# A gated graph layer on one core: one PSUM bank per tile's sum, an earlier second chunk, weights on two queues, norm steps on GpSimd

**Trace summary.** The page is one execution under the profiler, slowest core; times in us unless marked ns, Lnnn a source line. Parts: engine busy times, 40 slices in busy tenths (PEclk is TensorE's granted clock), DMA queues, the critical chain, the costliest instruction groups (busy, mean ns, idle before and its releaser), DMA issues.

```text
span 915.7 us, 11883 instructions
## 1 busy us (share of the span) xinstructions
PE 871.9 (95%) x3292; PEld 609.0 (67%) x3292; DVE 780.9 (85%) x705; ACT 552.3 (60%) x581; POOL 778.7 (85%) x296
## 2 busy tenths in 40 slices
PE   3689999999999999999999999999999999999994
PEld 1357676767677676767767676676777667677772
DVE  2767898997989889798988979888897989899782
ACT  1255675656566665656656565765666576566672
POOL 3469888898988989898898989889898988989891
PEclk9999999999999999999999999999999999999997
DMA  9999999999999999989999998999999999999920
GB/s 253 294 325 325 317 326 322 316 319 343 284 354 330 308 320 317 343 286 359 318 314 320 314 343 291 361 320 308 323 307 343 300 348 324 308 337 335 344 75 23
DMA packets 151734, 281.59 MB, mean 308 GB/s; under 512 B 5031, under 2 KB 18734, under 8 KB 151726
## 3 DMA queue, kind: packets, MB, share of 16 engines
q1 hardware_dynamic: 78862, 145.18, 49.5%
q10 hardware_dynamic: 72864, 136.32, 45.0%
HBM read 277.29 MB, written 4.19 MB: 307 GB/s over the span
## 4 chain that ended last, share of the span: by engine, by line
PE 59%; DVE 14%; POOL 12%; issue 6%; DMA 5%; SPq 2%; ACT 1%; DVEq 1%; POOLq 0%; ACTq 0%
POOL low L577 12%; PE ps_a L631 11%; PE ps_a L637 9%; PE ps_a L636 9%; DVE turned L319 9%; PE ps_a L647 8%; DMA raw<-in_adj 5%; PE ps_b L647 5%; PE ps_b L631 3%; PE ps_b L636 2%; PE ps_b L637 2%; DVE low L326 2%; PE ps_m L687 2%; DVE stats L377 1%; SPq L213 1%
## 5 line engine op out<-in xcount | busy, mean ns | idle before, releaser
L577 POOL TENSOR_TENSOR low<-turned,high 128x1536 fp32r<-128x1536 f32 (+1 forms) x256 | 752.5, 2957 | 101.0 <-ACT high L469 48.8
L319 DVE STREAM_TRANSPOSE turned<-raw 128x2048 f32<-128x2048 f32 x256 | 579.6, 2288 | 96.1 <-DMA raw<-in_adj 94.2
L469 ACT ACTIVATE high<-turned 128x1536 fp32r<-128x1536 f32 x256 | 379.7, 1489 | 312.0 <-DVE turned L319 110.5
L636 PE MATMUL ps_a<-high,x_low 128*128 128x512 f32 x384 | 201.2, 524 | 0.9 <-ACT high L469 0.9
L636 PE MATMUL ps_b<-high,x_low 128*128 128x512 f32 x384 | 198.5, 517 | 0.1
L637 PE MATMUL ps_a<-high,x_high 128*128 128x512 f32 x384 | 151.5, 394 | 0.0
L637 PE MATMUL ps_b<-high,x_high 128*128 128x512 f32 x384 | 151.1, 394 | 0.0
L631 PE MATMUL ps_a<-turned,x_whole 128*128 128x512 f32 x256 | 132.6, 600 | 6.3 <-DVE turned L319 6.3
L631 PE MATMUL ps_b<-turned,x_whole 128*128 128x512 f32 x256 | 130.6, 591 | 0.0
L647 PE MATMUL ps_b<-low,x_high 128*128 128x512 f32 x384 | 110.6, 396 | 4.6 <-DVE low L326 4.6
L647 PE MATMUL ps_a<-low,x_high 128*128 128x512 f32 x384 | 109.7, 394 | 4.5 <-DVE low L326 4.5
(11 more groups left out here) (95 smaller groups left out, 519.9 us busy)
## 6 DMA issues: line engine op xcount, KB each, us to landing
raw<-in_adj SPq DMA_DIRECT2D x126, 1024.0 KB, 12.6
raw<-in_adj ACTq DMA_DIRECT2D x126, 1024.0 KB, 13.5
rows<-in_x SPq DMA_DIRECT2D x16, 256.0 KB, 11.1
out<-work SPq DMA_DIRECT2D x15, 256.0 KB, 9.6
raw<-in_x ACTq DMA_DIRECT2D x8, 256.0 KB, 10.0
raw<-in_x SPq DMA_DIRECT2D x8, 256.0 KB, 9.0
raw<-in_adj ACTq DMA_DIRECT2D x4, 512.0 KB, 13.3
raw<-in_adj SPq DMA_DIRECT2D x4, 512.0 KB, 14.9
```

The lines of the kernel that those rows point to most:

```text
L319: nc.vector.transpose(dst, src).then_inc(piece_turned, 1)
L469: nc.scalar.activation(high[:, s % HALVES, :], turned[:, s % RING, 0:SPLIT, :].rearrange("p b r -> p (b r)"), ACT.Copy).then_inc(high_done, 1)
L577: nc.gpsimd.tensor_tensor(low[:, s % HALVES, 0:n], turned[:, s % RING, :, :].rearrange("p b r -> p (b r)")[:, 0:n], high[:, s % HALVES, 0: ...
L636: nc.tensor.matmul(ps[:, :], x_low[:, s, b * D:(b + 1) * D], rhs, start=False, stop=False)
```

**Starting point.**

| | before |
|---|---|
| median of 3 runs, us | 918.71 |
| profiled execution, its own time / span, us | 917.77 / 915.7 |
| TensorE matmuls busy | 871.9 us, 95% |
| GpSimd busy | 778.7 us, 85% |
| VectorE busy | 780.9 us, 85% |
| ScalarE busy | 552.3 us, 60% |
| DMA | 281.59 MB, mean 308 GB/s |
| mean granted TensorE clock | 0.991 |

**Reference program.**

```python
agg = adj @ x
msg = relu(agg @ W_msg.T + b_msg)
gi = msg @ W_ih.T + b_ih          # three parts: i_r, i_z, i_n
gh = x @ W_hh.T + b_hh            # three parts: h_r, h_z, h_n
r = sigmoid(i_r + h_r)
z = sigmoid(i_z + h_z)
n = tanh(i_n + r * h_n)
y = x + (1 - z) * n + z * x
out = (y - mean(y)) / sqrt(var(y) + 1e-5)   # per row, over 128 values
```

**Modification.**

- All 16 pieces of a tile are summed in one PSUM bank, even tiles in one and odd tiles in the other. ScalarE copies the whole sum to `agg` at piece 2 of the next tile (`copy_agg`); its copy of the half sum and VectorE's addition are gone. The loops of ScalarE and TensorE run over pairs of tiles.
- ScalarE issues its half of the second chunk (and waits for the split of x) before the first rounding, no longer after it.
- Three of the six weight and bias loads go from SyncE's queue to ScalarE's.
- VectorE prepares the weights before its first transposition instead of after piece 2.
- The two steps after the norm's moments (variance plus epsilon, minus the mean) go from VectorE to GpSimd, as two-tensor operations.

```diff
@@ -109,7 +109,6 @@
         agg, mixed, half_hn, y_flat = (work[:, k, :] for k in range(4))
         tanh_z = half_hn
         y = y_flat.rearrange("p (h d) -> p h d", d=D)
-        sum_a = sb("sum_a", [P, ROWS])
         msg_high = sb("msg_high", [P, ROWS], f32r)
         msg_low = sb("msg_low", [P, ROWS], f32r)
         state_high = sb("state_high", [P, ROWS], f32r)
@@ -119,7 +118,8 @@
         moments = sb("moments", [P, QUADS, 2])
         rstd = sb("rstd", [P, QUADS])
         var_eps = sb("var_eps", [P, QUADS])
-        eps = sb("eps", [P, 1])
+        four_eps = sb("four_eps", [P, QUADS])
+        zero = sb("zero", [P, QUADS])
         waited = sb("waited", [P, 1])
         minus_mean = sb("minus_mean", [P, QUADS])
         shift = sb("shift", [P, QUADS])
@@ -135,8 +135,7 @@
         bias = sb("bias", [P, 7])
         half_bias = sb("half_bias", [P, 3])
 
-        ps_a = bank("ps_a")
-        ps_b = bank("ps_b")
+        sums = (bank("ps_even"), bank("ps_odd"))
         ps_m = bank("ps_m")
         ps_h = bank("ps_h")
         ps_r = bank("ps_r")
@@ -170,7 +169,6 @@
         w_high_done = sem("w_high_done")
         w_low_done = sem("w_low_done")
         bias_done = sem("bias_done")
-        a_copied = sem("a_copied")
         agg_done = sem("agg_done")
         rows_in = sem("rows_in")
         state_turned = sem("state_turned")
@@ -254,10 +252,7 @@
             load_x(1)
             sp.dma_start(w_rows[:, 0, :], w_msg).then_inc(w_in, 16)
             sp.dma_start(w_rows[:, 1:4, :], w_ih.rearrange("(k e) d -> e k d", e=P)).then_inc(w_in, 16)
-            sp.dma_start(w_rows[:, 4:7, :], w_hh.rearrange("(k e) d -> e k d", e=P)).then_inc(w_in, 16)
-            sp.dma_start(bias_rows[0:1, :], b_msg.rearrange("(k e) -> k e", k=1)).then_inc(w_in, 16)
             sp.dma_start(bias_rows[1:4, :], b_ih.rearrange("(k e) -> k e", e=P)).then_inc(w_in, 16)
-            sp.dma_start(bias_rows[4:7, :], b_hh.rearrange("(k e) -> k e", e=P)).then_inc(w_in, 16)
             load_x(2)
             load_x(3)
             load_half(0)
@@ -343,10 +338,6 @@
 
             def gru(u, s):
 
-                if s == 3:
-                    ve.wait_ge(piece_used, PIECES * (u + 1))
-                    ve.wait_ge(a_copied, u + 1)
-                    nc.vector.tensor_tensor(agg, ps_b[:, :], sum_a[:, :], ALU.add).then_inc(agg_done, 1)
                 if s == 6:
                     ve.wait_ge(msg_high_done, u + 1)
                     nc.vector.tensor_tensor(msg_low[:, :], ps_m[:, :], msg_high[:, :].bitcast(fp32),
@@ -377,14 +368,9 @@
                         nc.vector.bn_stats(stats[:, h, :], ps_m[:, h * D:(h + 1) * D]).then_inc(stats_done, 1)
                     ve.wait_ge(stats_done, QUADS * (u + 1))
 
-                    nc.vector.tensor_copy(waited[:, :], eps[:, :])
+                    nc.vector.tensor_copy(waited[:, :], zero[:, 0:1])
                     for h in range(QUADS):
                         nc.vector.bn_aggr(moments[:, h, :], stats[:, h, :]).then_inc(moments_done, 1)
-                    ve.wait_ge(moments_done, QUADS * (u + 1))
-                    nc.vector.tensor_scalar(var_eps[:, :], moments[:, :, 1], 4 * EPS, None,
-                                            ALU.add).then_inc(var_done, 1)
-                    nc.vector.tensor_scalar(minus_mean[:, :], moments[:, :, 0], -1.0, None,
-                                            ALU.mult).then_inc(mean_done, 1)
 
             def prepare_weights():
                 ve.wait_ge(w_done, 2)
@@ -400,15 +386,15 @@
                 nc.vector.tensor_scalar(half_bias[:, :], half_bias[:, :], 0.5, None,
                                         ALU.mult).then_inc(bias_done, 1)
 
-            nc.vector.memset(eps[:, :], 0.0)
+            nc.vector.memset(zero[:, :], 0.0).then_inc(consts_done, 1)
+            nc.vector.memset(four_eps[:, :], 4 * EPS).then_inc(consts_done, 1)
             nc.vector.memset(minus_half[:, :], -0.5).then_inc(consts_done, 1)
             for q in range(QUARTERS):
                 split_x(q)
+            prepare_weights()
             for s in range(PIECES):
                 turn(0, s, True)
                 lows(0, s, True)
-                if s == 2:
-                    prepare_weights()
                 early(0, s)
             with ve.Fori(1, TILES) as t:
                 for s in range(PIECES):
@@ -482,8 +468,9 @@
                     act.wait_ge(state_turned, t + 1)
                     nc.scalar.activation(state_high[:, :], ps_h[:, :], ACT.Copy).then_inc(state_high_done, 1)
 
-            def gru(u, s):
+            def gru(u, s, odd):
                 if s == 2:
+                    copy_agg(u, odd)
                     act.wait_ge(hn_mm, u + 1)
                     if not isinstance(u, int) or u:
                         act.wait_ge(cand_scaled, u)
@@ -516,15 +503,19 @@
                         nc.scalar.activation(y[:, h, :], ps_m[:, h * D:(h + 1) * D], ACT.Identity,
                                              bias=shift[:, h:h + 1], scale=rstd[:, h:h + 1]).then_inc(normed, 1)
 
-            def copy_a(t, s):
-                if s == PIECES // 2 + 2:
-                    act.wait_ge(piece_used, PIECES * t + PIECES // 2)
-                    if not isinstance(t, int) or t:
-                        act.wait_ge(agg_done, t)
-                    nc.scalar.activation(sum_a[:, :], ps_a[:, :], ACT.Copy).then_inc(a_copied, 1)
-
-            for q in range(QUARTERS):
-                load_x(q)
+            def copy_agg(u, odd):
+                act.wait_ge(piece_used, PIECES * (u + 1))
+                if not isinstance(u, int) or u:
+                    act.wait_ge(msg_mm, u)
+                nc.scalar.activation(agg, sums[odd][:, :], ACT.Copy).then_inc(agg_done, 1)
+
+            load_x(0)
+            load_x(1)
+            act.dma_start(bias_rows[0:1, :], b_msg.rearrange("(k e) -> k e", k=1)).then_inc(w_in, 16)
+            act.dma_start(w_rows[:, 4:7, :], w_hh.rearrange("(k e) d -> e k d", e=P)).then_inc(w_in, 16)
+            act.dma_start(bias_rows[4:7, :], b_hh.rearrange("(k e) -> k e", e=P)).then_inc(w_in, 16)
+            load_x(2)
+            load_x(3)
             load_half(0)
             load_half(1)
             act.wait_ge(w_turned, 1)
@@ -534,31 +525,29 @@
                                  ACT.Copy).then_inc(w_high_done, 1)
             nc.scalar.activation(w_msg_t[:, :], ps_h[:, 0:D], ACT.Copy).then_inc(w_done, 1)
             nc.scalar.activation(bias[:, :], ps_m[:, 3 * D:3 * D + 7], ACT.Copy).then_inc(w_done, 1)
+            await_split()
+            load_chunk(0, 1)
             for s in range(PIECES):
                 next_chunk(0, s, False)
                 round_high(0, s, True)
-                copy_a(0, s)
                 early(0, s)
-                if s == 0:
-                    await_split()
-                    load_chunk(0, 1)
                 if s == PIECES - 1:
                     act.wait_ge(bias_done, 3)
-            with act.Fori(1, TILES - 1) as t:
-                for s in range(PIECES):
-                    next_chunk(t, s, False)
-                    round_high(t, s, False)
-                    copy_a(t, s)
-                    gru(t - 1, s)
-                    early(t, s)
+            with act.Fori(1, TILES - 2, 2) as pair:
+                for odd in (1, 0):
+                    t = pair + 1 - odd
+                    for s in range(PIECES):
+                        next_chunk(t, s, False)
+                        round_high(t, s, False)
+                        gru(t - 1, s, 1 - odd)
+                        early(t, s)
             for s in range(PIECES):
                 next_chunk(TILES - 1, s, True)
                 round_high(TILES - 1, s, False)
-                copy_a(TILES - 1, s)
-                gru(TILES - 2, s)
+                gru(TILES - 2, s, 0)
                 early(TILES - 1, s)
             for s in range(PIECES):
-                gru(TILES - 1, s)
+                gru(TILES - 1, s, 1)
 
 
         @block.gpsimd
@@ -587,6 +576,11 @@
 
             def gru(u, s):
                 if s == 13:
+                    pool.wait_ge(moments_done, QUADS * (u + 1))
+                    nc.gpsimd.tensor_tensor(var_eps[:, :], moments[:, :, 1], four_eps[:, :],
+                                            ALU.add).then_inc(var_done, 1)
+                    nc.gpsimd.tensor_tensor(minus_mean[:, :], zero[:, :], moments[:, :, 0],
+                                            ALU.subtract).then_inc(mean_done, 1)
                     pool.wait_ge(var_done, u + 1)
                     nc.gpsimd.tensor_tensor(rstd[:, :], var_eps[:, :], minus_half[:, :],
                                             ALU.pow).then_inc(rstd_done, 1)
@@ -598,7 +592,7 @@
             for q in range(QUARTERS):
                 if not low_by_vector(q):
                     split_low(q)
-            pool.wait_ge(consts_done, 1)
+            pool.wait_ge(consts_done, 3)
             for s in range(PIECES):
```

(39 more changed lines are left out.)

**Effect.** Change in run time: -1.2%.

The kernel after takes 907.28 us (median of 4 runs, 904.9 to 910.24) against 918.54 us before in the same comparison: ratio 0.9875, 95% interval 0.984 to 0.991, 11.3 us less. The forecast was 914.5 us with a range down to 911, so the direction was right and the gain more than twice the forecast one.

A forecast was written before the change was run, and what follows sets the result against it. The prediction took TensorE to bound the kernel past the start, so only the start could shorten it: 918.7 - 4.0 (second chunk) - 0.5 (two queues) + 0.3 (tail) = 914.5 us, range 911 to 918.

The forecast's parts named there:

- Step 1: Steady part: TensorE bounds at 52.98 us a tile, so VectorE's lost addition and two small operations count 0.
- Step 2: Steady part: GpSimd gains two small operations per tile; none of it bounds, counted 0.
- The strongest way to end slower: Each tile: GpSimd's low parts delayed half a microsecond, 7.5 us against 4.2 gained, about 922 us; chance of slower 0.07.
- Step 3: Start: ScalarE's half of the second adjacency chunk issued earlier gains 4.0 us, weights on two queues 0.5 us.
- the lower bound that the prediction gave: Start, second chunk's earlier issue: DMA traffic made up, 1.05 MB at 335 GB/s, 3.1 us; upper bound 5.4 us.
- Step 4: Steady part: VectorE loses an addition per tile, ScalarE copies once as before at another piece; counted 0.
- The tail: End of run: copy replaces the addition at about its price; norm steps on GpSimd cost perhaps 0.3 us more.

**Why the prediction was wrong.**

**The main cause.** The change took 11.3 us off (918.54 to 907.28), from two sources of like size, where 4.2 us were forecast. One is the start: with its three changes alone, added to the kernel before, 913.90 us against 919.82, 5.9 us less. The other is the norm's variance step on VectorE: with the two norm steps alone moved to GpSimd, 914.18 us against 919.82, 5.6 us less; and the whole change with these steps put back on VectorE takes 914.15 us. The two gains come to 11.5 us, which is the 11.3 within their uncertainty (about 2 us each). The prediction had the first, at 4.5 us, and counted the second as 0.

**Step 1, "TensorE bounds the steady part, so the small operations count 0": this is the step that failed.** It rested on the one interval between two tiles at the end of the run, 52.98 us, and on a chain of almost nothing but matmuls there. That was the only tile before that ran at this pace; the first of the 15 intervals was 53.93 us and the 13 between 53.56 and 53.83. In these 13 TensorE's piece 14 (of the 16 of a tile) took 4.25 to 4.29 us, against 3.63 in the one of 52.98: about 0.64 us each, 13 x 0.64 = 8.3 us. What it waited for was VectorE's remainder of the piece before, late by the variance step. The row for it was in the waits before, small and easy to pass over as it counts only the idle part between matmuls whose ends are modelled:

```profile
PE ps_b L647 <- DVE low L326: 4.6, 13, 0.4
PEld ps_b L647 <- DVE low L326: 10.2, 13, 0.8
```

13 waits in 15 tiles, on one engine's one line, are a wait of nearly every tile. The page before had a second sign, in its section on the chain that ended last: over the whole span TensorE had only 59% of it. After the change it has 80%; in the kernel before with the start's changes alone it has 55%, and with the variance step reading PSUM 82%.

```profile
PE 59%; DVE 14%; POOL 12%; issue 6%; DMA 5%; SPq 2%; ACT 1%; DVEq 1%; POOLq 0%; ACTq 0%
```

**Why two steps on 4 values per partition could cost that.** VectorE's variance step (variance plus epsilon) took 1.83 us at the median; in a middle tile it took 2.02 us and ended 0.03 us after the GpSimd operation in flight. It took 0.17 us in the tail, where GpSimd had nothing to do. In the tile of 52.98 us it took 0.31 us, and there TensorE didn't wait. With the same step on VectorE but its operand in PSUM, it took 0.16 us every time and the kernel 911.71 us (919.82 before), 8.1 us less. So the step wasn't slow, nor VectorE overloaded: it was held up by GpSimd with its operand and its result in SBUF, and not with the operand in PSUM. The Trainium skill says this in SBUF — State Buffer, section "SBUF: two separate sides": VectorE and GpSimd share a port pair as an exclusive lock for the whole instruction, and a VectorE operation in a two-port mode, or with two SBUF inputs, waits for the GpSimd one that came first. The trace agrees with that rule: 2.02 us, ending 0.03 us after GpSimd's. The Trainium skill, in Advanced Engine Details and Errata, section "VectorE Performance Modes", has as a condition of its two-port mode for one source that source and destination are in SBUF; the 0.16 us with a PSUM source agrees.

**Step 2, GpSimd's side.** The strongest way to end slower that the prediction named was that GpSimd, busy for 85% of the span before, would delay its remainders by the added steps, by half a microsecond per tile. The steps took about 0.2 us each, no wait of TensorE for a GpSimd remainder shows at piece 14 (3.65 us), and that way didn't come about.

**Step 3, the start: right in mechanism, 5.1 us in the profile against 4.5.** The prediction gave 4.0 us to ScalarE's earlier issue of its half of the second adjacency chunk and 0.5 to the loads on two queues. The total was near, the split was not, so that the near total is in part luck: with the queues alone the first state transposition came 2.5 us earlier, and the kernel took 914.91 us against 918.49. In the trace before, the last quarter of x landed at 23.05 us and the first chunk behind it, whose transposition began at 29.08; with the loads on two queues they were at 20.62 and 26.62. The other half is the second chunk's: it came 50.86 - 29.08 = 21.8 us behind the first chunk before, 20.9 with the queues alone, and 45.37 - 26.54 = 18.8 us behind it after. So its earlier issue is worth 2.1 us by this lag, or 2.6 as what is left of the 5.1, both below the lower bound that the prediction gave (3.1). That the preparation of the weights by VectorE costs nothing ahead of the transpositions held too: it took 5.6 us between transpositions before (36.76 to 42.34), while GpSimd was at work, and about 1.2 us after (24.09 to 25.30), while it was idle.

**Step 4, the single bank and ScalarE's copy: counted 0, and nothing measurable.** The start's changes alone take 913.90 us, those with the single bank and the copy 914.15, each uncertain by about 2 us. This part also takes the addition of the half sums off VectorE, 11 us of its busy time, so VectorE's load alone was not what counted.

**Where the rest of the 8.3 us went.** The 15 tiles became only 3.5 us shorter in the profiled pair. After the change nine take 52.5 to 53.03 us and six 53.5 to 54.8; those six hold 6.4 us over 52.97 (1.30 + 0.96 + 1.86 + 0.65 + 1.02 + 0.57). In each of the six VectorE waits for one adjacency chunk that lands 18.6 to 20.5 us after SyncE began to issue it; every other chunk it waits for past 70 us lands within 18.1 us. Past the start, VectorE's longest wait for the DMA grew from 4.0 to 5.6 us (waits after, from 70 to 870 us: total, times, longest):

```profile
DVE turned L314 <- DMA raw<-in_adj: 102.1, 40, 5.6
```

and around the longest one, which ends at 404.23 us, the DMA engines are fully busy and deliver less than at other times (last columns: granted clock, DMA share, GB/s):

```profile
378.00:384.00 6.00, 6.00 (x24) 4.24 (x23) 5.54 (x4) 3.70 (x5) 4.09 (x2) 1.00 1.05 377
384.00:390.00 6.00, 6.00 (x25) 4.19 (x24) 5.73 (x6) 3.59 (x3) 5.98 (x3) 1.00 1.02 218
390.00:396.00 6.00, 6.00 (x28) 4.41 (x27) 5.97 (x13) 4.10 (x4) 5.55 (x3) 1.00 1.05 300
396.00:402.00 6.00, 6.00 (x25) 4.22 (x24) 2.66 (x3) 3.93 (x5) 5.92 (x7) 1.00 1.07 224
```

The chunk that landed at 404.23 was issued by the two queues 19 to 20.5 us before. In the kernel before, the chunks that VectorE waited for past 120 us took 14 to 17 us, and none as long as these six. That the freed time is given back to late chunks is thus read from the traces, and no run shows it: how much is given back also differs from kernel to kernel, as with the norm steps alone on GpSimd the gain was 5.6 us, with the operand in PSUM 8.1. That it is a matter of volume is refuted: with an eighth less adjacency to load, the kernel took 910.46 us and kept long tiles. What makes single chunks land late, at 218 GB/s and full busy share, stays open; no run here varied the number of buffers, the size of a chunk or the row loads and stores that fall near it.

**The tail: 0.5 us shorter, forecast 0.3 longer.** The norm steps did cost about 0.1 us (from the moments to the first normed row 1.98 us before, 2.07 after). The gain lies before them, from VectorE's remainder of the message to the norm's statistics: 8.3 us before and 7.4 after. The matmuls there are the same ones, but a run of them started 0.43 us apart before and 0.23 after: the granted clock was 0.61 from 901 to 905 us before, part of it at 1.2 GHz, and 1.00 (2.4 GHz) from 892 to 896 after. In the 4 us ahead of that TensorE was busy for 2.04 us before and 2.40 after. No run ties this to the change.

**What to carry to other kernels.**

Before calling an engine the bound of a steady part, take the period of several tiles from a landmark and compare each with the best one; a part that is a little longer in nearly every tile is a wait, and a count of waits near the number of tiles names it. A chain taken from the last tile says nothing of the others; look at the chain's shares over the whole span too. Look at the longest duration of tiny operations, not only at their work: a 128x4 step with a median of 1.83 us and a minimum of 0.17 is being held up, and what ends at the same time as it does is the first suspect for the holder. In this kernel such a step next to a busy GpSimd was cheap on VectorE with its source in PSUM (0.16 us), and on GpSimd itself (about 0.2 us).

**What was not expected of the hardware.**

- The same VectorE step on 128x4 values took 0.17 us with GpSimd idle, 1.83 us at the median with GpSimd at work, and 0.16 us with GpSimd at work when it read PSUM. A one-column copy in SBUF, 0.15 us, was not held up at 458.15 us, with GpSimd at work; a 128x2 addition of two SBUF operands was (2.16 us before, 0.15 after, with GpSimd idle).
- DMA delivery swung between 218 and 377 GB/s within 12 us at a busy share of 1.02 to 1.05: a busy DMA isn't one at its peak.
- Three loads of 0.19 MB in all, moved to the other queue, brought the chunk behind them 2.5 us earlier, with the same DMA volume. The Trainium skill, in DMA: Bandwidth & Descriptors, section "Issuing engines are not separate DMA queues", grants issuing from several engines only the sequencer time of the issue. Most of the gain can be a cost of that kind: in the trace before, the three issues took 0.89 + 0.73 + 0.27 = 1.9 us on SyncE's queue, and with them moved its next load of x was issued at 4.98 us instead of 6.91. How much of the 2.5 us that gave, and how much the order of the transfers, wasn't told apart.
